# An attention and feed-forward layer: x added to the residual buffer two slots sooner, the norm's mean split from its variance, the last rows in halves

### What is the reference?

```python
# x: (4, 4096, 1024) f32; 16 query heads, 2 key heads of 64; window of 256 keys
q, k, v = x @ Wq + bq, x @ Wk + bk, x @ Wv + bv
probs = softmax(q . k over the window of 256)
x = layernorm(x + (probs . v) @ Wo + bo)           # first norm
prev = x shifted by one row
xr, xk = mu_r*x + (1-mu_r)*prev, mu_k*x + (1-mu_k)*prev
ffn = sigmoid(xr @ W_r.T) * (square(relu(xk @ W_k.T)) @ W_v.T)
out = layernorm(x + ffn)                           # second norm
```

### Which lines change?

GpSimd issues the add of x to a half of zx 4 slots after the slot of the rows that freed it, not 6. The norm is cut in two: `mean` works on the sums while ScalarE still sums the squares, and `scale` has one operation fewer that waits for another. For the last row tile the residual sum, the squares, the final scaling and the store are cut into halves of 512 columns, and the second half is scaled on VectorE.

```diff
--- before.py
+++ after.py
@@ -217,7 +217,7 @@
 
     s_cst, s_mx, s_rc, s_nm = sem("s_cst"), sem("s_mx"), sem("s_rc"), sem("s_nm")
     s_ed, s_z2, s_pc, s_d, s_mix = sem("s_ed"), sem("s_z2"), sem("s_pc"), sem("s_d"), sem("s_mix")
-    s_ka = sem("s_ka")
+    s_ka, s_oh = sem("s_ka"), sem("s_oh")
 
     s_ex, s_ea, s_ao, s_sq1 = sem("s_ex"), sem("s_ea"), sem("s_ao"), sem("s_sq1")
     s_y, s_sq2, s_o = sem("s_y"), sem("s_sq2"), sem("s_o")
@@ -487,12 +487,20 @@
                 e.wait_ge(s_sq2, r)
             if r >= 2:
                 e.wait_ge(s_ln2, r - 1)
-            e.activation(junk[:, :], zb[:, r % 2, :], AF.Square,
+            if r < 2 * NH - 1:
+                e.activation(junk[:, :], zb[:, r % 2, :], AF.Square,
+                             accum_out=st2[:, r % 2, 2:3]).then_inc(s_sq2, 1)
+                return
+            e.activation(junk[:, 0:512], zb[:, r % 2, 0:512], AF.Square,
                          accum_out=st2[:, r % 2, 2:3]).then_inc(s_sq2, 1)
+            e.wait_ge(s_z2, r + 2)
+            e.activation(junk[:, 512:1024], zb[:, r % 2, 512:1024], AF.Square,
+                         accum_out=st2[:, r % 2, 11:12]).then_inc(s_sq2, 1)
 
         def rows_out(r):
+            cols_out = D if r < 2 * NH - 1 else 512
             e.wait_ge(s_ln2, r + 1)
-            e.activation(zb[:, r % 2, :], zb[:, r % 2, :], AF.Identity,
+            e.activation(zb[:, r % 2, 0:cols_out], zb[:, r % 2, 0:cols_out], AF.Identity,
                          scale=st2[:, r % 2, 8:9], bias=st2[:, r % 2, 9:10]).then_inc(s_o, 1)
 
         for u in SLOT[-1]:
@@ -589,6 +597,17 @@
                                    ALU.mult, ALU.add,
                                    accum_out=st2[:, r % 2, 0:1]).then_inc(s_z2, 1)
 
+        def second_sum_half(half):
+
+            r = 2 * NH - 1
+            e.wait_ge(s_ed, DVE_COUNT[INDEX[("v", r, half)]])
+            if half == 0:
+                e.wait_ge(s_ln2, r - 1)
+            z = zb[:, r % 2, 512 * half:512 * half + 512]
+            e.scalar_tensor_tensor(z, z, 0.5, qy[:, r + 1, 4 * half:4 * half + 4, :].rearrange("p a b -> p (a b)"),
+                                   ALU.mult, ALU.add,
+                                   accum_out=st2[:, r % 2, half:half + 1]).then_inc(s_z2, 1)
+
         def shift_diff(h):
             par = h % 2
             e.wait_ge(d_yT[par], 16 * (2 * (h // 2) + 2 + par))
@@ -620,8 +639,11 @@
             if 0 <= b < NB and i in (0, 2):
                 normalise(b, i // 2)
             for u in SLOT[n - 1]:
-                if UNITS[u][0] == "v" and UNITS[u][2] == 1:
-                    second_sum(UNITS[u][1])
+                kind, r, half = UNITS[u]
+                if kind == "v" and r == 2 * NH - 1:
+                    second_sum_half(half)
+                elif kind == "v" and half == 1:
+                    second_sum(r)
             h, c = divmod(n - F0 + 10, FP)
             if 0 <= h < NH and c < 8:
                 if c == 0:
@@ -629,6 +651,10 @@
                 mix(h, c)
             for u in SLOT[n]:
                 evac(u)
+        r = 2 * NH - 1
+        e.wait_ge(s_ln2, r + 1)
+        e.tensor_scalar(zb[:, r % 2, 512:1024], zb[:, r % 2, 512:1024], st2[:, r % 2, 8:9], st2[:, r % 2, 9:10],
+                        ALU.mult, ALU.add).then_inc(s_oh, 1)
 
     def gpsimd(e):
         def x_piece(g, j):
@@ -681,16 +707,22 @@
 
         n_p = 0
 
-        def layer_norm(stat, two, masked, done):
+        def mean(stat, two):
 
             total = stat[:, 0:1]
             if two:
                 small(e.tensor_tensor(stat[:, 3:4], stat[:, 0:1], stat[:, 1:2], ALU.add))
                 total = stat[:, 3:4]
             small(e.tensor_scalar(stat[:, 4:5], total, -1.0 / D, 0.0, ALU.mult, ALU.add))
-            small(e.tensor_tensor(stat[:, 5:6], stat[:, 4:5], stat[:, 4:5], ALU.mult))
-            small(e.tensor_scalar(stat[:, 6:7], stat[:, 2:3], 1.0 / D, 1e-5, ALU.mult, ALU.add))
-            small(e.tensor_tensor(stat[:, 7:8], stat[:, 6:7], stat[:, 5:6], ALU.subtract))
+            small(e.tensor_scalar(stat[:, 5:6], stat[:, 4:5], stat[:, 4:5], 1e-5, ALU.mult, ALU.subtract))
+
+        def scale(stat, two, masked, done):
+
+            total = stat[:, 2:3]
+            if two:
+                small(e.tensor_tensor(stat[:, 6:7], stat[:, 2:3], stat[:, 11:12], ALU.add))
+                total = stat[:, 6:7]
+            small(e.tensor_scalar(stat[:, 7:8], total, 1.0 / D, stat[:, 5:6], ALU.mult, ALU.subtract))
             if masked:
                 small(e.tensor_tensor(stat[:, 10:11], stat[:, 7:8], mhalf[:, :], ALU.pow))
                 small(e.tensor_tensor(stat[:, 8:9], stat[:, 10:11], m_lo, ALU.mult))
@@ -702,10 +734,12 @@
         for n in range(NSLOT):
             if n - 1 in SQ1:
                 tau = SQ1.index(n - 1)
+                e.wait_ge(s_ed, DVE_COUNT[INDEX[("o", tau, 1)]])
+                mean(st1[:, tau % 2, :], True)
                 e.wait_ge(s_sq1, tau + 1)
-                layer_norm(st1[:, tau % 2, :], True, tau == 0, s_ln1)
-            if n - 6 in YOUT[:NT - 2]:
-                add_xres(YOUT.index(n - 6) + 2)
+                scale(st1[:, tau % 2, :], False, tau == 0, s_ln1)
+            if n - 4 in YOUT[:NT - 2]:
+                add_xres(YOUT.index(n - 4) + 2)
             piece = 3 * ((n - 12) // 4) + (n - 12) % 4 if n >= 12 and (n - 12) % 4 < 3 else -1
             if 0 <= piece < 36:
                 e.wait_ge(s_ex, n)
@@ -733,8 +767,11 @@
                 e.dma_start(w16vf[:, piece - 28, :], wvf_in.ap()[piece - 28]).then_inc(d_wvf, 16)
             if n - 1 in SQ2:
                 r = SQ2.index(n - 1)
-                e.wait_ge(s_sq2, r + 1)
-                layer_norm(st2[:, r % 2, :], False, False, s_ln2)
+                last = r == 2 * NH - 1
+                e.wait_ge(s_z2, r + 1 + last)
+                mean(st2[:, r % 2, :], last)
+                e.wait_ge(s_sq2, r + 1 + last)
+                scale(st2[:, r % 2, :], last, False, s_ln2)
 
     def sync(e):
         e.dma_start(cols[:, :], cols_in.ap()).then_inc(d_cols, 16)
@@ -781,10 +818,17 @@
                 e.wait_ge(s_o, r + 1)
                 if r >= 2:
                     e.wait_ge(d_out[r % 2], 16 * (r // 2))
-                e.dma_start(out.ap()[128 * r:128 * r + 128, :], zb[:, r % 2, :]) \
+                if r < 2 * NH - 1:
+                    e.dma_start(out.ap()[128 * r:128 * r + 128, :], zb[:, r % 2, :]) \
+                        .then_inc(d_out[r % 2], 16)
+                    continue
+                e.dma_start(out.ap()[128 * r:128 * r + 128, 0:512], zb[:, r % 2, 0:512]) \
+                    .then_inc(d_out[r % 2], 16)
+                e.wait_ge(s_oh, 1)
+                e.dma_start(out.ap()[128 * r:128 * r + 128, 512:1024], zb[:, r % 2, 512:1024]) \
                     .then_inc(d_out[r % 2], 16)
         e.wait_ge(d_out[0], 16 * NH)
-        e.wait_ge(d_out[1], 16 * NH)
+        e.wait_ge(d_out[1], 16 * (NH + 1))
 
     with nc.Block() as block:
         @block.sync
```

### What did one profiled run look like?

The page is one execution under the profiler, slowest core; times in us unless marked ns, Lnnn a source line. Parts: engine busy times, 40 slices in busy tenths (PEclk is TensorE's granted clock), DMA queues, the critical chain, the costliest instruction groups (busy, mean ns, idle before and its releaser), DMA issues.

```text
span 498.4 us, 10425 instructions; the slowest of 8 cores (490.4 to 498.4 us)
## 1 busy us (share of the span) xinstructions
PE 424.5 (85%) x2976; PEld 221.0 (44%) x3018; DVE 316.1 (63%) x792; ACT 331.9 (67%) x847; POOL 115.7 (23%) x297
## 2 busy tenths in 40 slices
PE   0878999689989888699799889998979989999990
PEld 0344444344444445464355345454335345464640
DVE  0046775355565667847887797997796897536321
ACT  1276879548585947685669579859669769455632
POOL 4222124022141214010123032132114033130303
PEclk9996999979989995989999999999999999999995
DMA  7999937948473758332157759766956849512112
GB/s 103 163 167 210 149 45 124 181 77 160 74 117 65 142 94 153 59 85 45 42 52 150 172 103 169 172 109 156 160 125 139 164 91 171 122 42 64 43 44 85
DMA packets 73864, 57.16 MB, mean 115 GB/s; under 512 B 59344, under 2 KB 60496, under 8 KB 73808
## 3 DMA queue, kind: packets, MB, share of 16 engines
q0 software_dynamic: 11600, 24.88, 31.9%
q1 hardware_dynamic: 62208, 31.61, 28.7%
HBM read 49.76 MB, written 8.39 MB: 117 GB/s over the span
## 4 chain that ended last, share of the span: by engine, by line
PE 55%; ACT 15%; issue 9%; DVE 9%; DMA 7%; POOL 2%; ACTq 0%; DVEq 0%; POOLq 0%; SPq 0%
PE pm L300 11%; PE pm L288 9%; PE pm L318 7%; PE pm L328 7%; PE po L353 6%; PE pm L310 5%; ACT p L392 5%; PE psc L243 4%; DVE nmax L537 4%; PE pm L267 3%; DMA zx<-xres 3%; DMA bufq<-wq 3%; ACT junk L473 2%; DVE zb L587 1%; ACT junk L490 1%
## 5 line engine op out<-in xcount | busy, mean ns | idle before, releaser
L392 ACT ACTIVATE p<-psc,nmax 128x320 bf16<-128x320 f32 x264 | 138.4, 538 | 93.8 <-DVE nmax L537 93.6
L537 DVE TENSOR_REDUCE nmax<-psc 128x2 f32<-128x640 f32 x132 | 108.0, 820 | 84.4 <-PE psc L249 84.0
L300 PE MATMUL pm<-w16o,ao 128*128 128x512 bf16 x262 | 65.9, 393 | 9.5 <-DVE zx L573 5.3
L549 DVE TENSOR_SCALAR p<-p,rall 128x320 bf16<-128x320 bf16 x264 | 62.6, 300 | 7.5 <-DVE rall L542 0.5
L288 PE MATMUL pm<-bufx,bufq 128*128 128x512 bf16 (+2 forms) x310 | 64.3, 353 | 2.6 <-issue 1.4
L310 PE MATMUL pm<-bufx,w16kf 128*128 128x256 bf16 x512 | 62.0, 277 | 2.7 <-ACT pt L406 1.6
L318 PE MATMUL pm<-w16r,bufx 128*128 128x512 bf16 x246 | 57.5, 379 | 3.9 <-ACT pt L406 1.6
L328 PE MATMUL pm<-w16vf,bufq 128*128 128x512 bf16 x247 | 58.1, 379 | 2.9 <-ACT pt L406 2.0
L392 ACT ACTIVATION_READ_ACCUMULATOR p<-psc,nmax 128x1 f32 x264 | 56.5, 214 | 0.0
L310 PEld LDWEIGHTS pm<-bufx,w16kf 128*128 128x128 bf16 x512 | 49.1, 99 | 14.1 <-issue 6.5
L243 PE MATMUL psc<-k,qy 64*128 64x320 bf16 x264 | 41.8, 314 | 11.9 <-ACT p L392 11.6
(11 more groups left out here) (75 smaller groups left out, 545.1 us busy)
## 6 DMA issues: line engine op xcount, KB each, us to landing
zx<-bo SPq DMA_DIRECT2D x17, 512.0 KB, 5.5
zx<-xres POOLq DMA_DIRECT2D x17, 512.0 KB, 6.0
out<-zb SPq DMA_DIRECT2D x16, 512.0 KB, 3.0
bufx<-xt POOLq DMA_DIRECT2D x16, 256.0 KB, 8.4
bufq<-wq POOLq DMA_DIRECT2D x4, 512.0 KB, 10.3
w16o<-wo POOLq DMA_DIRECT2D x8, 256.0 KB, 12.5
w16kf<-wkf POOLq DMA_DIRECT2D x8, 256.0 KB, 5.7
w16r<-wr POOLq DMA_DIRECT2D x8, 256.0 KB, 5.9
```

The costliest lines, as they stand in the source:

```text
L300: mm = e.matmul(pm[:, bank, :], ao[:, a % 2, kc, :], w16o[:, kc, 512 * b:512 * b + 512], start=(kc == 0), stop=(kc == KC - 1))
L392: a = e.activation(p16[:, b % 2, j // 2, g, j % 2, :], psc[:, 2 * (n % 2) + g, 0:320], AF.Exp, bias=nmax[:, n % 4, g:g + 1], accum_out=sal ...
L537: e.tensor_reduce(nmax[:, n % 4, :], psc[:, 2 * (n % 2):2 * (n % 2) + 2, 0:320], mybir.AxisListType.X, ALU.max, negate=True).then_inc(s_mx, 1)
L549: t = e.tensor_scalar(part, part, rall[:, b % 2, r:r + 1], None, ALU.mult)
```

### What were the times without the change?

| | before |
|---|---|
| median of 3 runs | 502.43 us (499.56 to 543.57) |
| the profiled execution, its own time | 499.95 us |
| span of its slowest core | 498.4 us (cores 490.4 to 498.4) |
| TensorE matmul busy | 424.5 us (85%) |
| ScalarE busy | 331.9 us (67%) |
| VectorE busy | 316.1 us (63%) |
| GpSimd busy | 115.7 us (23%) |
| mean granted TensorE clock | 0.951 of full speed on the slowest core |

### What was expected?

TensorE is busy 85% of the span, with time lost only where a slot waits and at the unhidden end. Gains of 3 us at the wait and 2 at the end: 502.4 to 497.4, predicted 497.5 us, range 493.5 to 502.5.

### Did it help?

Faster: a run takes 1.2% less time than it did.

| | before | after |
|---|---|---|
| median of the runs | 501.81 us (4 runs) | 494.31 us (493.76 to 497.73, 4 runs) |
| ratio | | 0.9876 [0.9841, 0.9912] |
| profiled execution, its own time | 499.95 us | 493.87 us |
| span of its slowest core | 498.4 us | 492.2 us |
| median of its eight cores | 494.0 us | 488.6 us |

What follows compares the result with a forecast made beforehand.

Steps and rivals of the forecast that it cites:

- 3 us back from the wait near 100 us: TensorE stands 5.0 us until the third row tile's x add lands; the change was to recover 3 us of that.
- The add leaves 2.4 us earlier because of its new slot: Third row tile's add of x goes ahead of one 256 KB x piece, leaving about 83.9 us instead of 86.29.
- Elsewhere the shorter norm is hidden: Away from the end, the shorter norm gains nothing, since its reader is two slots behind.
- 2 us at the end: After the last product, halves and a shorter norm save about 2.3 us; a second store gives back 0.3.
- the halved scaling: Final scaling of the last row tile, 1.24 us: cutting it into halves takes off about 0.5 us.
- the second store: At the end, storing the last row tile in two parts gives back 0.3 us of the gain.
- The strongest way to the other side: GpSimd's 10 us bias wait precedes two x pieces; if the third x group is held up, keys start 5 us late: 505 us.

### Why was the prediction right, and where its reasons were not?

The prediction was 497.5 us, within 493.5 to 502.5; measured were 494.31 us. It named the two places of the gain rightly: a wait near 100 us and the end. But it gave the wait to the new slot of the adds alone, and with that alone the kernel is no faster. That the sum came out is in part luck.

- **Main cause of the measured gain.** The third row tile's add of x lands before TensorE needs the PSUM bank that VectorE can free only with it. The stretch from about 88 to 110 us took 20.8 and 21.3 us in two profiles of the kernel before (median core) and 17.5 and 17.6 after: 3.3 to 3.7 us. The end of the program gives 1.48 more (14.13 to 12.65 us from the last but one eviction into zb, in both pairs), and two small waits near 410 and 460 us, gone with the shorter norm, give 0.57. Together these are 5.3 to 5.8 us, as much as the median core gained in the two pairs of profiles (5.4 and 5.6) and somewhat less than the 6.2 to 6.3 of the timed runs.
- **"3 us back from the wait near 100 us": the size was right, its make-up was not.** I took 3 of the 5.0 us of the profiled core. That core was the worst, one of two in 16 on which SyncE's transposed copy, in flight at the same time, was slow as well; the others of its profile had waited 1.2 to 2.4 us. But all of the wait went, and on six of eight cores the granted clock had fallen behind it (to 0.50 for the whole stretch from 100 to 105 us on the worst core), which I had left out: the cores that waited 1.2 and 1.6 us took 18.6 and 18.9 us for the stretch, one that waited 1.8 us and lost the clock took 20.8. In that trace waits of 1.2 and 1.6 us cost no clock and those of 1.8 us and more did; in the second profile of before the cores with 1.7 and 1.8 us kept it, and those with 2.1 us and more lost it.
- **"The add leaves 2.4 us earlier because of its new slot": true, and not enough.** With the adds alone moved the add did leave 1.5 to 2.4 us earlier, but the kernel was no faster (ratio 1.0033 [0.9977, 1.0088]), and with only the third add moved it was slower (1.01 [1.0061, 1.0139]). Its new time falls on that of SyncE's transposed copy of the row tile before. Issued between 0.1 us ahead of the copy and 0.3 us behind, the add took 10.8 to 19.6 us to land, and TensorE waited 0.9 to 9.6 us; issued further ahead it took 8.1 to 10.7, and TensorE did not wait. With the copy held back until the add had landed, the same moved adds gave a ratio of 0.9881 [0.9806, 0.9957], with the old norm and whole rows at the end. So the copy is a partner in it: shown.
- **"Elsewhere the shorter norm is hidden": wrong.** With the norm split alone the kernel ran at 0.9938 [0.9909, 0.9967], the median core 3.4 us shorter, of which only 1.2 came from the end. GpSimd issues its DMAs in one order with its small operations. A norm that ends 1.2 us sooner (2.0 instead of 3.2 us from the end of the squares to the first weight piece) lets the weight pieces behind it go sooner, and with the adds in their old slots the stretch fell from 21.3 to 18.5 us in one profile (the timed runs leave 1.6 us for it). In the full change the same 1.2 us also puts the add 0.4 to 1.9 us ahead of the copy, mostly clear of it: that, and not the slot alone, is what delivered the predicted 3 us. Norm and new slot are no sum: in the profiles the stretch gains 2.8 us by the norm alone, 3.7 by both, and by the slot alone 3.7 on some cores and a loss of over 7 on others.
- **"2 us at the end": 1.48.** Of this the norm gave 1.21 (12.93 us with the norm split alone; I had 1.0) and the halves 0.28 (12.93 to 12.65), where I had 1.0 net. The step that failed is the path: I counted half a microsecond for the halved scaling and 0.3 of cost for the second store, and neither is on the path to the end. The program ended 6.80 us behind the start of GpSimd's last small operation on every profiled core, because GpSimd's closing DRAIN took 6.60 us, and the stores had landed 2.1 to 2.9 us before the end. What counts of the halves is when that last operation starts. They brought the end of the squares forward by 1.0 us, but lengthened GpSimd's part behind the squares by 0.75: the mean needs the sums of both halves and is no longer hidden behind the squares, and one more operation joins the two sums of squares.
- **The strongest way to the other side** (GpSimd waits for the bias fill ahead of two x pieces, whose keys come late) did not happen. GpSimd waited 9.8 us, and nothing downstream did. The true danger was the collision with the copy. It is still in the changed kernel: on 1 of 16 profiled cores the add waited for its fill, left 0.11 us ahead of the copy, landed in 15.4 us, and TensorE waited 5.1.
- **What stays open.** How the add and the copy hinder one another: the rows show full DMA shares at 67 GB/s instead of 188, and no more. The offset alone does not fix the loss: at 0.14 us behind the copy one add took 10.8 us and another 19.6. In two of the 16 cores of before the copy was slow (11.2 and 13.0 us, against 4.4 to 7.7) with the add 1.7 us behind it, so another partner may exist; one of the two is the core whose 5.0 us the prediction read. That the weight pieces' head start is what shortens the landing with the norm split alone is argued from the order of issues. What GpSimd's closing DRAIN waits for is not shown.

### What carries over to other kernels?

Parts of a change need not add up. Where an engine issues DMAs in one order with small computations, shortening the computation moves the DMAs, and moving a DMA alone may drop it onto another engine's. Before moving a transfer, list what other engines issue within half a microsecond of its new time, on every core and not only on the slowest; the median of the cores showed here what the slowest core, ruled by chance collisions, hid. Before shortening the last steps of a program, find the engine that ends it: here it was GpSimd, whose last operation started 6.8 us before the end, and the steps behind that operation were free.

### What did the runs show of the hardware?

- An accumulating DMA of 512 KB from GpSimd and a transposed copy from SyncE, issued from 0.1 us ahead of the copy to 0.3 us behind it (eight cores of three kernels), landed in 10.8 to 19.6 us and 13.6 to 18.0 us. With the accumulating DMA 0.3 to 1.9 us ahead it took 8.1 to 10.7 us and the copy was the slow one, with 10.6 to 16.6; with it 0.48 us behind it took 7.7 to 9.3 and the copy 3.5 to 7.3. The Trainium skill, "DMA: Bandwidth & Descriptors", section "Queues, rings and completion order", says that each DMA engine takes turns between its queues packet by packet. That both land late together agrees; that 0.7 us of offset changes the landing from 8.4 to 19.6 us is not accounted for by it, and here the measurement decides.
- In the ten profiles TensorE's wait for the third add was 2.0 us or longer on 20 cores, and the granted clock fell behind it on all of them. It stayed at 1.00 wherever the wait was 1.7 us or shorter. Of the six waits of 1.8 and 1.9 us three were followed by the lower clock and three were not. After the longest wait, 9.6 us, the first eight products at the lower level took 3.45 us instead of 1.89.
- GpSimd's closing DRAIN took 6.60 us on all 80 profiled cores, and the span ended 6.80 to 6.81 us behind the start of GpSimd's last small operation, whichever way the rows were stored.
